# VectorE lays the minus maximum into the score banks of every second pair of key tiles, and its small jobs move to other periods

**Profiler page.** The page is one execution under the profiler, slowest core; times in us unless marked ns, Lnnn a source line. Parts: engine busy times, 40 slices in busy tenths (PEclk is TensorE's granted clock), DMA queues, the critical chain, the costliest instruction groups (busy, mean ns, idle before and its releaser), DMA issues.

```text
span 554.2 us, 17587 instructions; the slowest of 8 cores (543.6 to 554.2 us)
## 1 busy us (share of the span) xinstructions
PE 511.9 (92%) x7643; PEld 377.7 (68%) x7643; DVE 325.4 (59%) x427; ACT 374.9 (68%) x497; POOL 309.4 (56%) x266
## 2 busy tenths in 40 slices
PE   2988999999999999999999999999999999989997
PEld 1336777667666776667666766777777688868866
DVE  4885655567565656676556666565556544456332
ACT  3856767777777677767767776767777778734930
POOL 0706666666756666666666576666666677730000
PEclk9989999999999999999999999999999999997857
DMA  8683000000000010001000000000000000000000
GB/s 225 229 267 115 2 31 3 1 12 7 25 2 1 12 31 2 2 12 30 2 2 11 12 4 1 2 11 3 3 2 12 2 4 2 2 1 2 1 0 7
DMA packets 6126, 15.21 MB, mean 27 GB/s; under 512 B 914, under 2 KB 3490, under 8 KB 5794
## 3 DMA queue, kind: packets, MB, share of 16 engines
q1 hardware_dynamic: 6050, 14.09, 8.2%
HBM read 14.02 MB, written 0.07 MB: 25 GB/s over the span
## 4 chain that ended last, share of the span: by engine, by line
PE 72%; DVE 15%; ACT 8%; issue 3%; DMA 1%; POOL 0%; SPq 0%; ACTq 0%; DVEq 0%
PE ps L424 13%; PE ps L435 12%; PE ps L471 12%; DVE m_part L1036 6%; PE ps L492 5%; PE ps L488 5%; PE ps L446 4%; PE ps L490 4%; PE ps L463 4%; ACT p_raw L842 3%; ACT p_hi L851 3%; PE ps L507 3%; DVE v_sb L1055 2%; PE ps L759 1%; PE ps L526 1%
## 5 line engine op out<-in xcount | busy, mean ns | idle before, releaser
L1285 POOL TENSOR_TENSOR p_lo<-p_raw,p_hi 128x512 f16<-128x512 f32 x247 | 295.2, 1216 | 165.2 <-ACT p_hi L851 163.9
L1036 DVE TENSOR_REDUCE m_part<-ps 128x2 f32<-128x1024 f32 x128 | 155.1, 1220 | 84.3 <-PE ps L446 78.7
L842 ACT ACTIVATE p_raw<-ps 128x1024 f32<-128x1024 f32 x128 | 130.9, 1023 | 42.5 <-PE ps L471 32.8
L851 ACT ACTIVATE p_hi<-ps 128x1024 f16<-128x1024 f32 x128 | 131.4, 1026 | 0.0
L488 PE MATMUL ps<-v_sb,p_hi 128*128 128x65 f16 x1024 | 100.2, 192 | 0.6 <-POOL p_lo L1285 0.5
L490 PE MATMUL ps<-v_sb,p_hi 128*128 128x64 f16 x1024 | 100.2, 192 | 0.0
L492 PE MATMUL ps<-v_sb,p_lo 128*128 128x65 f16 x1024 | 100.0, 194 | 0.0
L490 PEld LDWEIGHTS ps<-v_sb,p_hi 128*128 128x128 f16 x1024 | 93.8, 97 | 5.2
L488 PEld LDWEIGHTS ps<-v_sb,p_hi 128*128 128x128 f16 x1024 | 93.9, 98 | 4.9 <-POOL p_lo L1285 0.6
L492 PEld LDWEIGHTS ps<-v_sb,p_lo 128*128 128x128 f16 x1024 | 93.8, 97 | 0.0
L435 PE MATMUL ps<-wv_hi,ctx_hi 128*128 128x128 f16 x512 | 89.4, 220 | 1.4 <-DVE k_lo L1029 1.4
(11 more groups left out here) (170 smaller groups left out, 764.0 us busy)
## 6 DMA issues: line engine op xcount, KB each, us to landing
stage<-in_ctx SPq DMA_DIRECT2D x8, 512.0 KB, 10.8
stage<-in_w SPq DMA_DIRECT2D x2, 2048.0 KB, 13.8
wqk_raw<-in_wqk SPq DMA_DIRECT2D x8, 256.0 KB, 5.4
wv_raw<-in_wv SPq DMA_DIRECT2D x8, 128.0 KB, 4.2
wo_raw<-in_wo SPq DMA_DIRECT2D x8, 128.0 KB, 2.2
aqk_T<-in_aqk SPq DMA_DIRECT2D x1, 512.0 KB, 13.9
avo_T<-in_avo SPq DMA_DIRECT2D x1, 512.0 KB, 15.4
x_sb<-in_x SPq DMA_DIRECT2D x1, 256.0 KB, 3.4
```

The costliest lines, as they stand in the source:

```text
L842: copy(p_raw[:, s:s + 2, :, :].rearrange("p k h q -> p h k q"), ps[:, first:first + 2, :].rearrange("p h (k q) -> p h k q", k=2), ACT.Exp, ...
L851: copy(p_hi[:, s:s + 2, :, :].rearrange("p k h q -> p h k q"), ps[:, first:first + 2, :].rearrange("p h (k q) -> p h k q", k=2), ACT.Exp, ...
L1036: nc.vector.tensor_reduce(m_part[:, j, t, :], ps[:, bank:bank + 2, :], AX.X, ALU.max) \
L1285: nc.gpsimd.tensor_tensor(p_lo[:, s % NP, :, :].rearrange("p h q -> p (h q)"), p_raw[:, s % NX, :, :].rearrange("p h q -> p (h q)"), p_hi[ ...
```

**Timings so far.**

| | before |
|---|---|
| time, median of 3 runs | 549.79 us (549.68 to 550.93) |
| the profiled execution: its time, its span | 556.06 us, 554.2 us (core 1, the slowest) |
| TensorE matmuls busy | 511.9 us, 92% |
| VectorE busy | 325.4 us, 59% |
| ScalarE busy | 374.9 us, 68% |
| GpSimd busy | 309.4 us, 56% |
| TensorE's granted clock, 60 to 495 us | 1.00 |
| VectorE, reduction of 128 x 1024 out of PSUM (L1036), mean | 1.22 us |
| VectorE, normalisation (L1078, L1081), in step 4 | 0.17 us and 1.07 us |
| VectorE, copy of the output sums (L1073), in step 4 | 0.43 us |
| VectorE, low weights (L1009), in step 4; of an eighth of the experts (L1061) | 1.18 us; 1.34 us |
| VectorE's last wait in periods with low weights for keys, in step 4 | 1.44 us, for ScalarE's high part |
| TensorE, transposition of the output (L519), addition's projection (L526), in step 4 | 0.41 us, 0.86 us |

**Reference program.**

```python
def cross_attention(query, key, value, w_q, w_k, w_v, w_o):     # 16 heads of 64
    scores = einsum('bhqd,bhkd->bhqk', q, k) * 64 ** -0.5        # 256 queries, 4096 keys
    attn = softmax(scores, axis=-1)                              # each row minus its maximum
    return (attn @ v, heads side by side) @ w_o

x = x + cross_attention(layernorm(x), ctx, ctx, ...)
x = x + hyperbolic_self_attention(layernorm(x), ...)
x = x + mixture_of_8_experts(layernorm(x), ...)
```

**Modification.** In steps 0 to 6, the pairs 2, 4, ... 14 no longer get the two matmuls of the minus maximum. VectorE copies it into their two banks (128 x 1024 float32) once the pair two before has been read, out of an SBUF tile `minus_max`. ScalarE fills that tile once a step, in `take_rows`, from the banks in which TensorE has just made the minus maximum for pair 1. The matmuls for pairs 1 and 0 now stand ahead of the first maxima of a step. On VectorE the normalisation goes from period 1 to the end of period 0, the addition of the projected output from period 3 to 2, and the low weights and the experts' parts each go one period later, with ScalarE's high parts left where they were.

```diff
--- before.py
+++ after.py
@@ -60,7 +60,7 @@
 LAST_V = (5, 6)
 AHEAD = 1
 
-OT_IN, Y_IN, SPLIT_V_IN, SPLIT_K_IN, Q_IN = 1, 3, 3, 4, 5
+OT_IN, Y_IN, SPLIT_V_IN, SPLIT_K_IN, Q_IN = 1, 2, 3, 4, 5
 FILLED, TAIL_FILLED = 4, 10
 LOW_BY_DVE = (3,)
 EXPERTS_IN = (2, 6)
@@ -121,6 +121,7 @@
         q_hi = sb("q_hi", [P, 3, TQ], FP16)
         q_lo = sb("q_lo", [P, 3, TQ], FP16)
         q_max = sb("q_max", [P, 2, TQ], FP16)
+        minus_max = sb("minus_max", [P, 2, TQ])
         by_max = sb("by_max", [P, P], FP16)
         v_sb = sb("v_sb", [P, NV, CS, 2, OW], FP16)
         p_raw = sb("p_raw", [P, NX, 2, TQ])
@@ -238,6 +239,9 @@
         s_mt = sem("s_mt")
         s_mr = sem("s_mr")
         s_sc = sem("s_sc")
+        s_bias = sem("s_bias")
+        s_rows = sem("s_rows")
+        s_laid = sem("s_laid")
         s_exp = sem("s_exp")
         s_hi = sem("s_hi")
         s_lo = sem("s_lo")
@@ -318,6 +322,11 @@
         def raw_chunk(j):
             return ctx_raw[j // (KCH // 2)][:, j % (KCH // 2), :, :]
 
+        LAID = tuple(range(2, PAIRS, 2))
+
+        def laid(n, pair):
+            return n < STEPS - 1 and pair in LAID
+
         def low_by_dve(g):
             return g >= (STEPS - 1) * SLOTS and (g % 4 in LOW_BY_DVE or g == STEPS * SLOTS - 3)
 
@@ -454,15 +463,25 @@
                     mm = pe.transpose(ps[:, SIDE, t * P:(t + 1) * P], m_neg[:, t, :], ident)
                 mm.then_inc(s_mt, 1)
 
+            def bias(n, pair):
+
+                at_least(pe, s_hi, 2 * (n * PAIRS + pair - 1))
+                for h in range(2):
+                    mm = pe.matmul(ps[:, SCORE_BANKS[pair % 2][h], :].rearrange("p (k q) -> p k q", k=2),
+                                   by_max[MINE[h], :],
+                                   q_max[MINE[h], n % 2, :].unsqueeze(1).to_broadcast([P // 2, 2, TQ]),
+                                   start=True, stop=False, skip_group_check=True)
+                return mm
+
             def scores(n, pair):
 
-
-                at_least(pe, s_hi, 2 * (n * PAIRS + pair - 1))
+                if laid(n, pair):
+                    pe.wait_ge(s_laid, n * len(LAID) + LAID.index(pair) + 1)
+                elif pair > 1:
+                    bias(n, pair)
+                elif pair == 1:
+                    pe.wait_ge(s_rows, n + 1)
                 banks = SCORE_BANKS[pair % 2]
-                for h in range(2):
-                    pe.matmul(ps[:, banks[h], :].rearrange("p (k q) -> p k q", k=2), by_max[MINE[h], :],
-                              q_max[MINE[h], n % 2, :].unsqueeze(1).to_broadcast([P // 2, 2, TQ]),
-                              start=True, stop=False, skip_group_check=True)
                 for k in range(2):
                     s = 2 * pair + k
                     keys, cols = slice(s * P, (s + 1) * P), slice(k * TQ, (k + 1) * TQ)
@@ -548,9 +567,11 @@
                     at_least(pe, s_ya, n)
                 if q == Q_IN + 1 and n + 2 < STEPS:
                     pe.wait_ge(s_ql, n + 3)
-                maxima(2 * q, n + 1, MX)
                 if q == 0:
                     begin(n)
+                    bias(n, 1).then_inc(s_bias, 1)
+                    bias(n, 0)
+                maxima(2 * q, n + 1, MX)
                 scores(n, 2 * q)
                 scores(n, 2 * q + 1)
                 pe.wait_ge(s_red, (n + 1) * NU + 2 * q + 1)
@@ -843,6 +866,12 @@
                      ps[:, first:first + 2, :].rearrange("p h (k q) -> p h k q", k=2),
                      ACT.Exp, scale=XSCALE).then_inc(s_exp, 2)
 
+            def take_rows(n):
+                act.wait_ge(s_bias, n + 1)
+                at_least(act, s_laid, n * len(LAID))
+                first = SCORE_BANKS[1][0]
+                copy(minus_max[:, :, :], ps[:, first:first + 2, 0:TQ], ACT.Copy).then_inc(s_rows, 1)
+
             def high_parts(n, pair):
                 done = n * PAIRS + pair
                 act.wait_ge(s_sc, done + 1)
@@ -855,6 +884,8 @@
             def step(n):
                 last = n == STEPS - 1
                 for q in range(PERIODS):
+                    if q == 0:
+                        take_rows(n)
                     exponentials(n, 2 * q)
                     high_parts(n, 2 * q)
                     m, j = divmod((n + 1) * KCH + q + AHEAD, KCH)
@@ -1067,6 +1098,15 @@
                 tt(p_lo[:, s % NP, :, :].rearrange("p h q -> p (h q)"), p_raw[:, s % NX, :, :].rearrange("p h q -> p (h q)"),
                    p_hi[:, s % NP, :, :].rearrange("p h q -> p (h q)"), ALU.subtract).then_inc(s_lod, 1)
 
+            def lay(n, pair):
+
+                dve.wait_ge(s_hi, 2 * (n * PAIRS + pair - 1))
+                if pair == LAID[0]:
+                    dve.wait_ge(s_rows, n + 1)
+                first = SCORE_BANKS[pair % 2][0]
+                nc.vector.tensor_copy(ps[:, first:first + 2, :].rearrange("p h (k q) -> p h k q", k=2),
+                                      minus_max[:, :, :].unsqueeze(2).to_broadcast([P, 2, 2, TQ])).then_inc(s_laid, 1)
+
             def take_output(n):
                 dve.wait_ge(s_pv, (n + 1) * SLOTS)
                 at_least(dve, s_on, n)
@@ -1101,8 +1141,6 @@
                         maxima(2 * q + 1, n + 1, MX)
                         if q == PERIODS - 1:
                             take_max(n + 1)
-                    if q == OT_IN and n > 0:
-                        normalise(n - 1)
                     if last:
                         take_v(q, n, LAST_V[q % 2])
                     for s in range(4 * q, 4 * q + 2):
@@ -1111,6 +1149,8 @@
                     m, j = divmod((n + 1) * KCH + q + AHEAD, KCH)
                     if m < STEPS:
                         take_k(j, m, PV)
+                    if laid(n, 2 * q + 2):
+                        lay(n, 2 * q + 2)
                     if q == Y_IN + last and n > 0:
                         add_output(n - 1, SIDE)
                     if q == Q_IN and n + 2 < STEPS:
@@ -1118,14 +1158,15 @@
                     for s in range(4 * q + 2, 4 * q + 4):
                         if low_by_dve(n * SLOTS + s):
                             low_p(n, s)
-                    if q == SPLIT_V_IN and n + 1 < STEPS:
+                    if q == SPLIT_V_IN + 1 and n + 1 < STEPS:
                         split_v(n + 1)
-                    if q == SPLIT_K_IN and n + 2 < STEPS:
+                    if q == SPLIT_K_IN + 1 and n + 2 < STEPS:
                         split_k(n + 2)
-                    if q in EXPERTS_IN and 0 < n < 5:
-                        split_experts(2 * (n - 1) + EXPERTS_IN.index(q))
+                    if q - 1 in EXPERTS_IN and 0 < n < 5:
+                        split_experts(2 * (n - 1) + EXPERTS_IN.index(q - 1))
                     if q == 0 and n > 0:
                         take_output(n - 1)
+                        normalise(n - 1)
 
             def split_context(j):
                 high_done(dve, j)
```

**Effect.** Run time went down by 3.1%.

The changed kernel takes 533.01 us (median of 4 runs, 532.89 to 533.33), against 550.18 us before (4 runs). The ratio is 0.9688, 95% interval 0.9671 to 0.9705: 3.1% faster, 17 us. The forecast was 542 us, so the direction was right, but the gain was twice the 8 us forecast, and the time lies outside the range. The profiled execution took 532.89 us, with a span of 531.1 us on core 4. Two executions further down were 17 to 21 us slower than their fellows, with two cores at a granted clock of 0.92 to 0.93, and are left out of the medians.

A forecast was written before the change was run, and what follows sets the result against it. TensorE's order of work bounds cross-attention, with a VectorE-set stretch each period. Per experts step 2.8 + 0.6 + 1.0 gained, 0.95 + 0.36 + 0.6 + 0.43 lost: about 2.1 us, 8.4 over four; 542 us, 80% between 537 and 549.

The forecast's parts named there:

- the matmuls taken away: Ahead of the key projection: removing 0.21 us a pair, 10.3 us over 49, counts almost nothing, as TensorE then waits longer.
- the late jobs: VectorE jobs in cross-attention that delay the next reduction; moving them was the expected gain, 2.8 + 0.6 + 1.0 us per experts step.
- two experts' parts: VectorE, a period later ScalarE's high part is ready: 1.4 us saved in each of eight periods, 2.8 per step.
- the low weights for keys: VectorE job moved a period later: some 0.6 us saved in six periods.
- 1.0 for the normalisation: Its period lasts 8.08 us; without the wait 6.64 plus a 0.41 transposition, so 1.0 less in six steps.
- how late the second jobs make the next reduction: VectorE's copy of about 1.2 us fits alone, ending at 5.9 of 6.64; with a second job it doesn't.
- output copy and normalisation: Beside VectorE's laying copy, these make the next reduction 0.95 us late.
- the low weights for values: Beside VectorE's laying copy, this job makes the next reduction 0.36 us late.
- 0.6 for the experts' part: Beside VectorE's laying copy, this job makes the next reduction 0.6 us late, in four steps.
- the matmuls ahead of the first maxima: TensorE matmuls ahead of a step's first maxima: cost another 0.43 us.
- The way to a slower time: VectorE copy of 2 us instead of 1.2 while GpSimd reads SBUF: some 3 us a step, about 562 us; slower 0.14.

**Why the prediction missed the size.**

**The main cause of the result.** The gain comes from the jobs that VectorE does at other times, and not from the matmuls taken off TensorE. With only the jobs moved, the kernel before took 529.8 us instead of 550.4 (ratio 0.9617); with only the minus maximum laid by VectorE it took 550.1 us (ratio 0.9996); both together 533.0 us. On top of the moved jobs, the laying costs some 3 to 4 us.

**Right: the matmuls taken away were said to save almost nothing.** Each pair costs TensorE 0.21 us, 10.3 us over 49 pairs. But the key projection waits for a PSUM bank that VectorE empties behind its first reduction, and that chain didn't move: a plain period lasts 6.64 us before and after. The forecast that TensorE would arrive earlier and wait longer came true: with the laying alone its matmuls wait 9.4 us there instead of 2.7. The row it was read from, 19.1 us in 49 waits, was weaker ground than it looked. It is the wait of the weight load; the matmuls waited in only 13 periods, as TensorE and VectorE were ready at the same moment. Not quite nothing is left of the gain: in periods where TensorE has a side job, which waits for the second reduction, 0.12 to 0.16 us are saved.

**Right: the late jobs were holding up the reductions.** Before, VectorE, which runs its program in order, waited 2.08 us for ScalarE's high part of the experts' weights in period 2. The next maxima were ready at 295.90, but their reduction came at 297.36, 1.4 us late, and with it the key projection. The chain of waits of the kernel before at this place (start, us, what):

```profile
295.12 0.95 ACT stage L793
296.09 1.34 DVE stage L1061
297.43 1.14 DVE m_part L1036
298.57 0.61 DVE v_sb L1055
```

One period later the part is ready. Forecast for moving all jobs, per step with experts: 2.8 for two experts' parts, 0.6 for the low weights for keys, 1.0 for the normalisation, 4.4 in all; measured with the jobs moved alone: 59.70 less 55.60, 4.10 us. By place it is less neat: period 1 gained 1.25 and not 1.0, and moving the addition from period 3 to 2, which the forecast had not counted, took 0.72 off period 3 but left period 2 0.89 above a plain one; periods 5 and 7 lost 0.16 and 0.24. Putting the experts' parts alone back into the changed kernel cost 7.6 us (540.6 against 533.0), and putting the normalisation alone back 5 to 6 us (538.6).

**Wrong: how late the second jobs make the next reduction.** This is the step that failed. The prediction added the durations of the copy and of a second job and took off, per step with experts, 0.95 us for output copy and normalisation, 0.36 for the low weights for values (its own durations give 0.45: 5.9 plus 1.18 less 6.64), 0.6 for the experts' part and 0.43 for the matmuls ahead of the first maxima, 2.34 in all. Measured, as the difference between the changed kernel and the one with the jobs moved alone, it is 56.23 less 55.60, 0.63 us. By place: period 0 lost 0.60 instead of 0.95, period 3 lost 0.24 instead of 0.6, period 4 nothing instead of 0.36, period 7 lost 0.23 instead of 0.43, and periods 1, 2 and 5 gained 0.12 to 0.16 each. The 1.7 us too much here, less the 0.3 us too much among the gains, are the 1.4 us by which a step came out better than forecast (3.5 against 2.1). Over four steps that is 5.5 us. The other steps, where nothing was forecast, gained as well: step 0 1.4 us, step 5 1.3, step 6 0.9 up to its last period. Two things made the terms of periods 0, 3 and 4 too large; in period 7 the matmuls ahead of the first maxima cost 0.44 where period 6 was late (with the laying alone), and about half of that elsewhere:

- A duration is not what an instruction holds its engine for. Where the next instruction on VectorE does not need the result, it starts 0.07 to 0.10 us before the recorded end of the one before: the copy of 1.22 us at 295.98 is followed by a job at 297.11. In period 3 that is 0.26 us of the 0.36 too much, in period 0 some 0.2 of the 0.35. The Trainium skill, Perfetto Trace Analysis, section "DVE / Act Engine Instruction (TENSOR_ADD, Activation, etc)", says that the recorded end comes only with the acknowledged write, while the next one may begin its prefetch when execution ends; these rows agree.
- The jobs were priced by durations that they had at their old places. The low weights for values took 1.18 us there and 0.41 us at the new one. The timelines of VectorE and GpSimd of the changed kernel, step 4, period 4, in that order:

```profile
297.11 0.41 DVE L1040 SCALAR_TENSOR_TENSOR wv_lo<-wv_raw,wv_hi 128x256 f16<-128x256 f32 x1
```

```profile
297.25 1.29 POOL L1326 TENSOR_TENSOR p_lo<-p_raw,p_hi 128x512 f16<-128x512 f32 x1 [1.12 <-ACT p_hi L880]
```

VectorE starts first here, and is not delayed. The same two engines in the kernel before:

```profile
303.49 1.18 DVE L1009 SCALAR_TENSOR_TENSOR wv_lo<-wv_raw,wv_hi 128x256 f16<-128x256 f32 x1 [0.85 <-ACT wv_hi L804]
```

```profile
303.23 1.16 POOL L1285 TENSOR_TENSOR p_lo<-p_raw,p_hi 128x512 f16<-128x512 f32 x1 [2.08 <-ACT p_hi L851]
```

VectorE's job starts 0.26 us after GpSimd's and ends at 304.67, 0.28 after that one's end. The normalisation shows the same in three kernels: 1.07 us where it starts 0.36 after a GpSimd instruction (before), 0.91 where it starts 0.52 after one (changed kernel), and 0.42 with the jobs moved alone, where it starts at 266.46 and GpSimd at 266.84. In the three cases with GpSimd first, VectorE's job ends 1.43 to 1.44 us after GpSimd's start.

**The way to a slower time** was a copy of 2 us, slowed by GpSimd's reads of SBUF. All 49 copies took 1.216 to 1.220 us, though 41 of them started while a GpSimd instruction was under way, which went on for another 0.13 to 0.38 us. The Trainium skill, SBUF — State Buffer, section "Who interferes with whom", says that a VectorE instruction with two SBUF inputs contends with a GpSimd one that reads SBUF, and one with at most one SBUF input outside the two-port modes does not. The trace agrees on both: the low weights read two SBUF tiles and took 1.18 us behind a GpSimd instruction and 0.41 otherwise; the copy reads one and took 1.22 either way.

**Open.** By place the whole gain is found: 15.2 us in steps 1 to 5, 1.4 in step 0, 0.9 in step 6 up to its last period, less 0.4 ahead of step 0. In period 7 the matmuls ahead of the first maxima mostly cost only half of their 0.43 us; that TensorE's side job there, which comes earlier, gives back the other half is argued and not shown. That GpSimd is what slows VectorE's jobs with two SBUF inputs is read from the traces, and not isolated by a run.

**What to carry to other kernels.**

In an engine that runs its program in order, look for jobs that stand where their input isn't ready yet and that have a time-critical instruction behind them: the wait in the bracket of the job becomes the lateness of the next one, and moving the job to where its input is ready gives that back (1.4 us for each experts' part here). Before taking work off the busiest engine, see whether another engine's path ends at the same moment. Here the chain of waits named the removed matmuls, yet 10 us of them were worth nothing alone, because VectorE's reduction and its next job took just as long beside them. And when a slot is filled with several jobs, add distances between starts, and price each job at its new place: a neighbour on GpSimd changed one by a factor of three.

**What was not expected of the hardware.**

The same VectorE instruction, 128 x 256 with two SBUF inputs, took 0.41 to 0.42 us when it began before GpSimd's and 1.18 us when it began 0.26 us after it: it waited for the GpSimd instruction under way, and not for the next one right behind. The mean of GpSimd's instructions fell as well with the change, from 1.216 to 1.196 us. And 98 matmuls fewer on an engine that was 92% busy left a period of the cross-attention as long as it was, 6.64 us.
